# Attention context kept by feature and normalised by spread reciprocals, with the output projection issued one chunk ahead

## The diff under test

The context stays by feature. After ScalarE's copy SyncE moves each head's 16 rows of features by DMA into a tile `ctx_t` (features on partitions), and each head's row of 512 sums into a tile `sums`, spread over 16 partitions with 32 each. After each second group of a block of eight heads (16 "joins"), VectorE takes the reciprocals of a 128x32 tile, SyncE writes them to DRAM and reads them back broadcast over the 16 features of each head, and Pool multiplies the chunk's 128x512 tile in place. The transposes of `ctx_out` and `front`, ScalarE's copies of the transposed context and VectorE's `context` are gone, and the PSUM banks of the scores simply alternate. The projection is a function of its own, `project_out(c)`; TensorE issues that of chunk c + 1 before `back(c)`, and `rank(c)` follows `back(c)` directly.

```diff
+        rec_rows = nc.dram_tensor("rec_rows", [2, 2 * QUAD, CHUNK], f32, kind="Internal").ap()
...
-        rec = piece(16).rearrange("p (t j) -> p t j", j=QUAD)
+        sums = piece(CHUNKS * 32).rearrange("p (c n) -> p c n", c=CHUNKS)
...
-        ctx_tok = call[:, :].rearrange("p (b t f) -> p b t f", b=B, f=H)
+        ctx_t = call[:, :].rearrange("p (b k s) -> p b k s", b=B, k=KC)
...
+        rec_all = t3[:, (QUAD + 2) * CHUNK:(QUAD + 4) * CHUNK].rearrange("p (n s) -> p n s", n=2)
...
-        SCORE, ST, CTX, TOP = 0, 1, 2, 3
+        ST, TOP = 0, 1
         NF = STEPS * FILLS
-        CTX_AT, TOP_AT = 5, 27
-        wide, narrow = [], []
-        for i in range(AHEAD):
-            wide.append((SCORE, i))
-            if i == FILLS + 4:
-                narrow.append((TOP, 0))
+        TOP_AT = 27
+        JOINS = STEPS // 2
+        narrow = [(TOP, 0)]
         for i in range(NF):
             narrow += [(ST, 2 * i), (ST, 2 * i + 1)]
-            if i + AHEAD < NF:
-                wide.append((SCORE, i + AHEAD))
-            if i % FILLS == CTX_AT and i > FILLS:
-                wide.append((CTX, i // FILLS - 1))
             if i % FILLS == TOP_AT and i // FILLS + 1 < STEPS:
                 narrow.append((TOP, i // FILLS + 1))
-        wide.append((CTX, STEPS - 1))
-        at_wide = {fill: at for at, fill in enumerate(wide)}
         at_narrow = {fill: at for at, fill in enumerate(narrow)}
+        def join_step(q):
+            return (2 * (q // CHUNKS) + 1) * CHUNKS + q % CHUNKS
+        join_of = {join_step(q): q for q in range(JOINS)}
+        def joined(q):
+            return ctx_t[:, q // CHUNKS // KC, q // CHUNKS % KC, q % CHUNKS * CHUNK:(q % CHUNKS + 1) * CHUNK]
...
-            first = 2 * (at_wide[SCORE, i] % 2)
+            first = 2 * (i % 2)
...
+            def move_context(n):
+                g, c = n // CHUNKS, n % CHUNKS
+                k = g % (HEADS // QUAD) // 2
+                sp.wait_ge(acc_out, n + 1)
+                for j in range(QUAD):
+                    at = (g % 2) * (QUAD * HD) + j * HD
+                    sp.dma_start(ctx_t[at:at + HD, g // (HEADS // QUAD), k, c * CHUNK:(c + 1) * CHUNK],
+                                 acc_sb[32 * j:32 * j + HD, n % 2, :]).then_inc(acc_moved[n % 2], 16)
+                    sp.dma_start(sums[at:at + HD, c, :],
+                                 acc_sb[32 * j + HD:32 * j + HD + 1, n % 2, :]).then_inc(acc_moved[n % 2], 16)
+            def spread_reciprocal(q):
+                sp.wait_ge(rec_ready, q + 1)
+                if q > 1:
+                    sp.wait_ge(ctx_done, q - 1)
+                rows = rec_rows[q % 2]
+                sp.dma_start(rows.rearrange("h (a n) -> (h a) n", n=32), sums[:, q % CHUNKS, :]).then_inc(rec_out, 16)
+                sp.wait_ge(rec_out, 16 * (q + 1))
+                sp.dma_start(rec_all[:, q % 2, :],
+                             rows.unsqueeze(1).to_broadcast([2 * QUAD, HD, CHUNK])).then_inc(rec_in[q % 2], 16)
...
             for n in range(STEPS):
+                if n - 2 in join_of:
+                    spread_reciprocal(join_of[n - 2])
+                if n > 0:
+                    move_context(n - 1)
                 if n + 1 < STEPS:
                     load_m(n + 1)
...
+            spread_reciprocal(JOINS - 2)
+            move_context(STEPS - 1)
+            spread_reciprocal(JOINS - 1)
...
-                wide_free((SCORE, i))
+                if i >= 2:
+                    pe.wait_ge(max_done, i - 1)
...
-            def ctx_out(n):
-                pe.wait_ge(acc_out, n + 1)
-                wide_free((CTX, n))
-                for t in range(TILES):
-                    last = nc.tensor.transpose(ctx_bank(n)[:, t * P:(t + 1) * P],
-                                               acc_sb[:, n % 2, t * P:(t + 1) * P], idf[:, :])
-                last.then_inc(ctx_mm, 1)
...
+            def project_out(c):
+                pe.wait_ge(ctx_done, JOINS - CHUNKS + c + 1)
                 if c == 0:
-                    pe.wait_ge(ctx_done, STEPS)
                     pe.wait_ge(wog_ready, B)
-                if c:
-                    pe.wait_ge(gl_copied, c)
-                    pe.wait_ge(gl_read, c)
-                for b in range(B):
-                    for k in range(KC):
-                        for t in range(TILES):
-                            last = nc.tensor.transpose(ps[:, 2 * b + k, t * P:(t + 1) * P],
-                                                       ctx_tok[:, b, c * TILES + t, k * P:(k + 1) * P], idf[:, :])
-                    last.then_inc(ct_mm, 1)
-                for b in range(B):
-                    pe.wait_ge(ct_ready, (c * B + b + 1) * KC)
+                    pe.wait_ge(acc_out, STEPS)
+                for b in range(B):
                     if c:
                         pe.wait_ge(proj_read, (c - 1) * B + (b + 1))
                     for t in range(TILES):
                         for k in range(KC):
+                            at = c * CHUNK + t * P
                             last = mm(ps[:, 4 + 2 * b + t // 2, (t % 2) * H:(t % 2 + 1) * H],
-                                      ctx_t[b][:, k, t * P:(t + 1) * P], wog[:, b, k, :],
+                                      ctx_t[:, b, k, at:at + P], wog[:, b, k, :],
                                       start=(k == 0), stop=(k == KC - 1))
                     last.then_inc(proj_mm, 1)
...
             def back(c):
                 if c:
+                    pe.wait_ge(gl_copied, c)
+                    pe.wait_ge(gl_read, c)
                     pe.wait_ge(rank_read, c)
...
-            front(0)
+            project_out(0)
             for c in range(CHUNKS):
+                if c + 1 < CHUNKS:
+                    project_out(c + 1)
                 back(c)
-                if c + 1 < CHUNKS:
-                    front(c + 1)
                 rank(c)
...
-                    act.wait_ge(ctx_mm, n - 1)
+                    act.wait_ge(acc_moved[n % 2], n // 2 * (2 * QUAD * 16))
...
-            def front(c):
-                for b in range(B):
-                    act.wait_ge(ct_mm, c * B + (b + 1))
-                    if c:
-                        act.wait_ge(proj_mm, (c - 1) * B + (b + 1))
-                    for k in range(KC):
-                        nc.scalar.activation(ctx_t[b][:, k, :], ps[:, 2 * b + k, :], ACT.Copy).then_inc(ct_ready, 1)
...
+                if c == 1:
+                    act.wait_ge(ctx_done, JOINS)
...
-            def context_rec(n):
-                if n > 0:
-                    dve.wait_ge(ctx_done, n)
-                dve.wait_ge(ctx_mm, n + 1)
-                v.reciprocal(rec, ctx_of(n)[:, :, :, HD]).then_inc(rec_ready, 1)
-            def context(n):
-                g, c = n // CHUNKS, n % CHUNKS
-                dve.wait_ge(rec_ready, n + 1)
-                h = QUAD * (g % (HEADS // QUAD))
-                v.tensor_tensor(
-                    ctx_tok[:, g // (HEADS // QUAD), c * TILES:(c + 1) * TILES, h * HD:(h + QUAD) * HD].rearrange(
-                        "p t (j d) -> p t j d", d=HD),
-                    ctx_of(n)[:, :, :, 0:HD], rec.unsqueeze(3).to_broadcast([P, TILES, QUAD, HD]),
-                    ALU.mult).then_inc(ctx_done, 1)
+            def reciprocal_of(q):
+                n = join_step(q)
+                dve.wait_ge(acc_moved[n % 2], (n // 2 + 1) * (2 * QUAD * 16))
+                v.reciprocal(sums[:, n % CHUNKS, :], sums[:, n % CHUNKS, :]).then_inc(rec_ready, 1)
             for i in range(NF):
                 n, u = i // FILLS, i % FILLS
                 if u == 1 and n > 0:
                     top(n - 1)
                 at = i - AHEAD
-                if at > FILLS and at % FILLS == CTX_AT:
-                    context_rec(at // FILLS - 1)
-                    context(at // FILLS - 1)
+                if at >= 0 and at % FILLS == 20 and at // FILLS - 1 in join_of:
+                    reciprocal_of(join_of[at // FILLS - 1])
             top(STEPS - 1)
-            for n in (STEPS - 2, STEPS - 1):
-                context_rec(n)
-                context(n)
+            reciprocal_of(JOINS - 2)
...
             for c in range(CHUNKS):
                 proj_add(c)
+                if c == 0:
+                    reciprocal_of(JOINS - 1)
...
+            def join(q):
+                pool.wait_ge(rec_in[q % 2], (q // 2 + 1) * 16)
+                g.tensor_tensor(joined(q), joined(q), rec_all[:, q % 2, :], ALU.mult).then_inc(ctx_done, 1)
...
+                if n - 2 in join_of:
+                    join(join_of[n - 2])
+            join(JOINS - 2)
...
+            join(JOINS - 1)
             for c in range(CHUNKS):
                 send_rows(c)
```

More of the change, by code:

```diff
@@ L125, in build @@
         turn_at = sb("turn_at", [P, SLOTS], i32)
-        small = sb("small", [P, 384])
+        small = sb("small", [P, 404])
         stage = ExitStack()
@@ L191, in build @@
         hc_all = sb_late("hc_all", [P, B, KC, CHUNK])
```

(30 more changed lines are left out.)

## What the kernel has to compute

```python
def _L0_attn_ref(hidden_states, ...):          # H = 256, 16 heads of 16, B = 2, S = 2048
    ...
    scores = jnp.einsum('bhqd,bhkd->bhqk', q, k) / jnp.sqrt(jnp.asarray(HD, x.dtype))
    probs = jax.nn.softmax(scores, axis=-1)
    ctx = jnp.einsum('bhqk,bhkd->bhqd', probs, v)
    ctx = ctx.transpose(0, 2, 1, 3).reshape(B, S, H)
    out = jnp.einsum('bsh,oh->bso', ctx, W_out) + b_out
    return x + out

def _L0_ffn_ref(x, gate_w, gate_b, w1, b1, w2, b2, w3, b3):
    probs = jax.nn.softmax(x @ gate_w.T + gate_b, axis=-1)
    _, topi = jax.lax.top_k(probs, K)          # 8 experts, 2 chosen for each token
    ...
    for e in range(E):
        h = jax.nn.relu(x @ w1[e] + b1[e])
        h = jax.nn.relu(h @ w2[e] + b2[e])
        out = out + cw[..., e:e + 1] * (h @ w3[e] + b3[e])
    return out

h = _layernorm(x) * (1 + ca) + sa
x = x + ga * _L0_attn_ref(h, ...)
h = _layernorm(x) * (1 + cb) + sb
x = x + gb * _L0_ffn_ref(h, ...)
```

## Where the time went without the edit

| | |
|---|---|
| median of 3 runs | 1971.63 us (1969.41 to 1978.72) |
| profiled execution, its own time | 1980.35 us |
| its span in the profile | 1978.5 us |
| PE busy | 1763.1 us (89%) |
| DVE busy | 1638.3 us (83%) |
| ACT busy | 1397.3 us (71%) |
| POOL busy | 478.4 us (24%) |
| granted TensorE clock, mean | 0.933 of full speed |

### Its profile

How to read it: one execution, slowest core, us unless ns; L and a number is a source line. 1 busy time by engine, 2 the same in 40 slices (tenths; PEclk the granted TensorE clock), 3 DMA queues, 4 the chain that set the end, 5 groups by cost and what they waited for, 6 DMA issues and landing times. The chain is left out here.

```text
span 1978.5 us, 36730 instructions
## 1 busy us (share of the span) xinstructions
PE 1763.1 (89%) x14556; PEld 818.9 (41%) x14556; DVE 1638.3 (83%) x2045; ACT 1397.3 (71%) x2559; POOL 478.4 (24%) x548
## 2 busy tenths in 40 slices
PE   6884999999999999999999999999999561789886
PEld 3451333333333333333333333333334450678775
DVE  7867899999999999999999999999980554556664
ACT  4550588888888888888888888888888431545453
POOL 3441132111321113210000000000000256256555
PEclk8895799999999999999999999999999665999997
DMA  4547013332262242433213103100000224688884
GB/s 149 170 134 124 18 58 118 70 111 69 80 146 79 68 101 81 123 69 102 69 45 62 26 25 57 28 11 10 10 2 2 70 81 169 206 225 218 227 233 59
DMA packets 117684, 183.24 MB, mean 93 GB/s; under 512 B 13126, under 2 KB 89484, under 8 KB 113036
## 3 DMA queue, kind: packets, MB, share of 16 engines
q1 hardware_dynamic: 101036, 159.82, 28.9%
q0 software_dynamic: 16480, 21.11, 5.8%
HBM read 87.34 MB, written 93.03 MB: 91 GB/s over the span
## 5 line engine op out<-in xcount | busy, mean ns | idle before, releaser
L1263 DVE TENSOR_REDUCE small<-ps 128x2 f32<-128x1024 f32 x1024 | 1250.3, 1225 | 57.4 <-PE ps L689 50.5
L1003 ACT ACTIVATE prob<-ps 128x512 f32<-128x512 f32 x1024 | 555.7, 597 | 100.4 <-PE ps L702 83.0
L1003 ACT ACTIVATE t<-ps 128x512 f32<-128x512 f32 x1024 | 555.0, 595 | 87.4 <-PE ps L702 69.3
L702 PE MATMUL ps<-q,k 50*128 50x512 f32 x2048 | 536.4, 501 | 1.4 <-DMA q<-mrows 1.4
L689 PE MATMUL ps<-k,q 48*128 48x512 f32 x2048 | 444.1, 413 | 28.6 <-DMA k<-k_parts 15.5
L702 PEld LDWEIGHTS ps<-q,k 50*128 50x128 f32 x2048 | 208.1, 184 | 431.2 <-ACT t L1003 200.7
L724 PE MATMUL ps<-t,vall 128*17 128x256 f32 x4096 | 322.6, 387 | 8.8 <-ACT t L984 8.8
L724 PE MATMUL ps<-prob,vall 128*17 128x256 f32 x4096 | 321.7, 386 | 0.5 <-ACT prob L1003 0.5
L1558 POOL CAST mparts<-small 128x8 fp32r<-128x8 f32 x64 | 10.4, 191 | 1029.1 <-DVE small L1270 1029.1
L689 PEld LDWEIGHTS ps<-k,q 48*128 48x128 f32 x2048 | 209.6, 192 | 48.2 <-DVE small L1263 31.5
L1647 POOL DMA_INDIRECT out<-ys,hs x92 | 151.4, 1646 | 138.5 <-DVE ys L1477 81.2
(11 more groups left out here) (191 smaller groups left out, 1549.9 us busy)
## 6 DMA issues: line engine op xcount, KB each, us to landing
sorted_rows<-pad_row SPq DMA_DIRECT2D x72, 520.0 KB, 6.2
wx<-w_parts SPq DMA_DIRECT2D x23, 1538.0 KB
q<-q_parts SPq DMA_DIRECT2D x192, 64.0 KB, 2.8
k<-k_parts SPq DMA_DIRECT2D x48, 256.0 KB, 9.7
hs<-sorted_rows SPq DMA_DIRECT2D x23, 520.0 KB, 4.1
q_parts<-parts SPq DMA_DIRECT2D x16, 512.0 KB, 5.7
k_parts<-parts SPq DMA_DIRECT2D x16, 512.0 KB, 7.3
raw<-w SPq DMA_DIRECT2D x24, 256.0 KB
```

The costliest lines, as they stand in the source:

```text
L702: mm(bank_of(i, j), k6[h, n // CHUNKS % 2, r, k * P:(k + 1) * P], q6[h, n % 3, r, :], start=True, stop=True).then_inc(st_mm[j], 1)
L1003: nc.scalar.activation(prob[k % 2][:, 2 * r + j, :], bank_of(i, j), ACT.Exp, scale=HD ** -0.5).then_inc(exp_done, 1)
L1263: v.tensor_reduce(mx[n % 2][:, t, r, :, kb], pair_of(i), AX.X, ALU.max).then_inc(max_done, 1)
```

## On the chip

Run time went down by 0.9%.

The kernel after the change takes 1955.13 us (median of 4 runs, 1950.03 to 1960.21), the kernel before 1971.02 us beside it: a ratio of 0.991, 95% interval 0.989 to 0.993. The forecast was 1936 us. The profiled execution has a span of 1958.3 us, 20.2 us less than before.

The account below looks back on a forecast made before the run. Attention was taken as bound by VectorE's nearly back-to-back row-maximum reductions, with TensorE at the same pace. 24.3 - 4.0 + 3.9 + 11.5 = 35.7 us saved, from 1971.6 to about 1936 us, range 1920 to 1953.

Parts of the forecast that it names:

- The step that failed: Attention: DMAs, Pool's multiplies and SyncE's work are new, but their consumers come a step or more later; no cost counted.
- The way to be slower that the prediction named: Attention: SyncE's in-order transfers and round trip delay maxima and query loads, 1.6 us per step, 51 us, 1987 us; slower 0.04.
- The context between two reductions: Attention: context work between reduction runs costs 0.81 us a step; 30 of 32 contexts inside the stage, 24.3 us go.
- Sixteen reciprocals that give back 4.0 us: Attention, VectorE: sixteen reciprocals return, sized by the old one at 0.25 us each, costing 4.0 us.
- The premise: Attention: VectorE's reductions run nearly back to back, TensorE keeps pace; anything between two reductions on either engine lengthens the stage.
- The projection starts at once behind attention: Behind attention: first chunk's context is complete long before, so projection need not await transposes and copies; 3.9 us saved.
- The rank matmuls no longer stand behind the next chunk's transposes and projection: Routing stage: VectorE's 13.5 us wait in four chunks falls to 0.51 us each, about 11.5 us saved.

## Review

### Why the prediction was wrong in size, though right in direction

The change was forecast to save 35.7 us and saved about 16. The main cause: in two of 32 attention steps the context's transfers came 4.0 and 5.9 us after VectorE's reciprocal wanted them; TensorE stopped, and its granted clock then stood at 0.50 for about 18 and 26 us, with fills of 2.13 us in place of 1.23. The four intervals between steps concerned are 27.4 us longer than the others together. With only the padding rows moved to steps that load no keys, both waits are gone and the kernel takes 1931.95 us, against 1955.13 as changed and 1971.92 for the kernel before in the runs beside it.

The step that failed was the sentence that DMAs, Pool's multiplies and SyncE's work are new, but that their consumers come a step or more later. That is true of Pool's multiply. It is not of VectorE's reciprocal: it comes within the step after its data, and the order in which SyncE issues was not laid out beside it. SyncE waits for the store of the reciprocals to DRAM before it reads them back and sends the next context, 11.5 us where the next keys have just been asked for (1.4 to 3.5 us where neither keys nor padding rows were), and begins late where padding rows were sent as well. With the context issued ahead of that store, and nothing else changed, the kernel took 1933.86 us. The Trainium skill, page "DMA: Bandwidth & Descriptors", section "Anatomy of one DMA — SWDGE (gpsimd) path", says that a wait for a semaphore is spent on the issuing sequencer, before the transfer is handed over; that section is about transfers that GpSimd issues, and these are SyncE's. The trace of the changed kernel agrees for SyncE: it issued nothing from 551.05 to 557.97 us, then the read back, and at 558.66 us the first piece of the context.

The way to be slower that the prediction named had the right mechanism, SyncE's order and the round trip, but the wrong victim and shape: loads of maxima and queries, a stall of 1.6 us in each of 32 steps, 51 us. It was the reciprocals, in two steps, and 27 us. No price was put on the clock, and it is the larger part: VectorE's two waits are 9.9 us of the 27.4, and TensorE's two stops 8.5; the rest are fills at the low clock. That the stop brings the low clock, and not the traffic, was shown by pauses of 4 and 5 extra reductions on VectorE in the kernel without late transfers: 1955.10 us, 23 us more, with the clock at 0.50 behind both. The same nine reductions, one in each of nine steps, made these steps 3.3 us longer in all (1935.59 us for the kernel), with the clock at full speed. The Trainium skill, page "TensorE: Matmul & The Clock Gate", Part 1, says that the clock is gated and that activity releases it. The rows agree in that it fell behind each of the four long stops and rose while TensorE worked; what decides when it rises they do not show, for TensorE was busy 17.69 of the 18.00 us at 0.50 behind the first stop.

The terms of the sum:

- The context between two reductions, 0.81 us a step, 24.3 us for 30 steps. Right in kind and a little small: an undisturbed step is 41.04 us before and 40.12 after, 0.92 us. From the first once-a-step reduction beside running fills to the last copy of the accumulator, the kernel with the padding rows moved, and so without late transfers, takes 1248.9 us against 1276.5 before: 27.6 us.
- Sixteen reciprocals that give back 4.0 us. Wrong: a step with one takes 40.13 us, one without 40.12. The premise was that what is put between two reductions lengthens the stage on either engine. VectorE looked full, its reductions back to back, but TensorE's pace sets the step: behind a reciprocal the next five reductions came every 1.18 us, before it every 1.23, so VectorE catches up. Of an extra 1.13 us on VectorE only 0.37 reached the step's length.
- The projection starts at once behind attention, 3.9 us. Right: 3.8 us.
- The rank matmuls no longer stand behind the next chunk's transposes and projection, 11.5 us. Right: VectorE's wait went from 13.5 to 2.0 us, 11.5 us. The whole stage from the last copy to the first load of sorted rows became 17.5 us shorter, 2 us more than these two terms.

With the two waits away the change saves 40.0 us (1971.92 - 1931.95), against the 35.7 of the sum. In the profiles the two stretches save 27.6 and 17.4 us, 45.0; the profiled execution of the kernel before, 1980.35 us, was slower than the median of its runs. So the sum without the transfers was somewhat small, not too large; what was missing was the place where an engine had to wait for them.

One gain of the profile is not the change's work as far as the traces tell: at the start of attention the granted clock rose some 6 us earlier than in the profile of before, and the first step ended 3.0 us earlier. The span is 20.2 us shorter with it. The interval between the first two once-a-step reductions varies from profile to profile: 46.3 us before, 43.4 after, and 46.2 to 49.1 with the four later edits, none of which touches it.

### What to carry to other kernels

When work moves to DMAs, lay the issuing queue's order and its waits, step by step, beside the moment at which each result is wanted, and look at the step where all the rare transfers meet, not at the usual one: 30 of 32 steps here hid the transfers, the two others ate the gain. On an engine that waits in order, send what is wanted soon before any wait for a round trip. And where TensorE runs without a break, price a single long stop at more than its length (here 27.4 us for waits of 9.9, and 22.9 for pauses of 10.2), and break an unavoidable one into short ones, as the nine single reductions, a step apart, show.

### What the runs showed of the hardware

A stop of TensorE of 3.3 to 5.2 us took the granted clock from 1.00 to 0.50 in all four cases, and it came back only after some 10 to 26 us in which TensorE worked nearly without a break (18 and 26 us behind the two late transfers, with stops of 3.3 and 5.2 us; about 10 and 25 us behind the two pauses without one, with stops of 3.7 and 4.8). How long it stays low differs between stops of like length, and why stays open: the two late transfers cost 27.4 us here, two pauses of much the same length 22.9. Nine pieces of work on VectorE of 1.13 us each, a step apart, left it at 1.00.

The store of the reciprocals to DRAM, 16 KB, held SyncE from its issue to that of the read back for 1.4 to 3.5 us in the changed kernel where neither keys nor padding rows had just been sent, 5.6 to 6.5 behind 4 x 520 KB of padding rows, 12.6 behind 6 x 256 KB of keys, and 11.3 to 11.5 behind both.
